# State-space and expert block on one core: zeros through GpSimd's queue, shared jobs ahead of side jobs, last state columns kept by ScalarE

**Profile.** One profiled execution on the slowest core, in us unless ns is written; L12 is line 12 of the kernel. 1 busy time (PEld: TensorE's weight loads), 2 busy tenths in 40 slices (PEclk: granted clock), 3 DMA queues, 4 the chain that ended last, 5 costly groups with the idle time before them and its releaser, 6 DMA issues.

```text
span 1499.3 us, 19578 instructions
## 1 busy us (share of the span) xinstructions
PE 1167.6 (78%) x5708; PEld 866.9 (58%) x5708; DVE 1311.4 (87%) x1773; ACT 943.6 (63%) x1454; POOL 934.4 (62%) x724
## 2 busy tenths in 40 slices
PE   3703788778888789879988989799879988988730
PEld 2301456445555467668676767677667766767620
DVE  6208889798987999999999999999999999999746
ACT  1302654535445457888879888887888889769400
POOL 0000478798877666876667767776877777677700
PEclk9855799999999999999999999999999999999865
DMA  9799244556545456766667656666666667567488
GB/s 343 225 221 211 70 142 152 192 190 200 169 155 195 139 167 214 232 201 230 198 221 232 213 201 246 203 207 223 231 202 234 195 218 230 188 234 247 146 275 293
DMA packets 138984, 310.52 MB, mean 207 GB/s; under 512 B 13872, under 2 KB 74944, under 8 KB 138752
## 3 DMA queue, kind: packets, MB, share of 16 engines
q1 hardware_dynamic: 98848, 248.35, 50.4%
q10 hardware_dynamic: 29472, 32.05, 8.6%
q0 software_dynamic: 10560, 28.90, 5.0%
HBM read 243.59 MB, written 65.65 MB: 206 GB/s over the span
## 4 chain that ended last, share of the span: by engine, by line
PE 28%; DVE 21%; issue 17%; POOL 15%; ACT 11%; ACTq 3%; DMA 3%; DVEq 1%; POOLq 0%; SPq 0%
POOL scanbuf L1087 10%; DVE scanbuf L1154 7%; DVE y L1143 6%; PE fh L560 5%; PE fh L649 5%; PE y L690 4%; POOL slot_inputs L1071 3%; ACTq L788 3%; ACT L809 3%; ACT scanbuf L886 3%; PE po L631 2%; PE po L593 2%; PE fh L671 2%; DVE region L1164 2%; PE po L582 1%
## 5 line engine op out<-in xcount | busy, mean ns | idle before, releaser
L1087 POOL TENSOR_TENSOR scanbuf<-scanbuf,spreadbuf 128x1024 f32<-128x1024 f32 x256 | 602.4, 2353 | 286.1 <-DVE y L1143 280.6
L886 ACT ACTIVATE scanbuf<-region,am 128x512 f32<-128x512 f32 x512 | 340.2, 715 | 222.7 <-DVE scanbuf L1154 171.1
L1154 DVE TENSOR_TENSOR_SCAN scanbuf<-scanbuf,state,y 128x512 f32<-128x512 f32 x384 | 468.8, 1261 | 0.0
L1143 DVE TENSOR_TENSOR y<-region,spreadbuf 128x512 f32<-128x512 f32 x512 | 357.1, 741 | 0.0
L690 PE MATMUL y<-ident,scanbuf 128*128 128x128 f32 x2048 | 282.7, 283 | 90.5 <-POOL scanbuf L1087 89.7
L690 PEld LDWEIGHTS y<-ident,scanbuf 128*128 128x128 f32 x2048 | 241.6, 146 | 143.3 <-POOL scanbuf L1087 123.6
L649 PE MATMUL fh<-moebuf,wp 128*128 128x256 f32 x992 | 252.3, 400 | 32.8 <-ACT moebuf L892 30.3
L649 PEld LDWEIGHTS fh<-moebuf,wp 128*128 128x128 f32 x992 | 191.7, 200 | 84.3 <-ACT moebuf L892 40.8
L1093 POOL DMA_INDIRECT expert_outputs<-moebuf,iy x124 | 156.1, 1259 | 24.4 <-issue 18.5
L1077 POOL COPY state<-scanbuf 128x2 f32<-128x2 f32 x192 | 57.2, 298 | 154.8 <-DVE scanbuf L1154 154.1
L1154 DVE TENSOR_TENSOR_SCAN scanbuf<-scanbuf,y 128x512 f32<-128x512 f32 x128 | 148.5, 1200 | 0.3 <-ACT scanbuf L886 0.3
(11 more groups left out here) (135 smaller groups left out, 1454.7 us busy)
## 6 DMA issues: line engine op xcount, KB each, us to landing
spreadbuf<-bc_rows SPq DMA_DIRECT2D x256, 512.0 KB, 4.8
wp<-in_packs SPq DMA_DIRECT2D x62, 514.0 KB, 5.3
slot_inputs<-zero ACTq DMA_DIRECT2D x4, 3983.5 KB, 43.6
moebuf<-slot_inputs SPq DMA_DIRECT2D x62, 257.0 KB, 5.3
wp<-in_packs SPq DMA_DIRECT2D x62, 257.0 KB, 4.9
region<-expert_outputs ACTq DMA_DIRECT2D x24, 512.0 KB, 5.8
partial_sums<-xa SPq DMA_DIRECT2D x16, 512.0 KB, 5.9
xa<-partial_sums SPq DMA_DIRECT2D x16, 512.0 KB, 5.4
```

Of the source, the lines that this page charges most:

```text
L886: e = sa.activation(dA[q % DAR][:, i, :], delta[:, d, :], ACT.Exp, scale=am[:, at:at + 1])
L1087: gp.tensor_tensor(hC[q % 3], h[q % 3], Cb[k % 2], ALU.mult).then_inc(s_hC, 1)
L1143: dv.tensor_tensor(dBu[i][:, :], du[:, d, :], Bb[k % 2][:, i, :], ALU.mult).then_inc(s_dBu, 1)
L1154: dv.tensor_tensor_scan(h[q % 3][:, i, :], dA[q % DAR][:, i, :], dBu[i][:, :], 0.0 if first else state[:, at:at + 1], ALU.mult, ALU.add).t ...
```

**Timings so far.**

| what | before |
|---|---|
| median of three runs | 1504.88 us |
| the profiled execution's own time | 1501.14 us |
| its span | 1499.3 us |
| PE, DVE, ACT, POOL busy | 1167.6, 1311.4, 943.6, 934.4 us |
| DVE busy, 400 to 500 us (with the shared expert) | 86.60 of 100 us |
| DVE busy, 800 to 900 us | 99.94 of 100 us |
| DVE busy, 80 to 120 us | 4.21 of 40 us |

**Task.**

```python
xn = layernorm(x)                                  # x: 2 x 2048 x 256, float32
x_, res = split(xn @ W_in)                         # 512 channels each
u = silu(conv(x_) + conv_b)                        # 4 taps along the tokens
delta, Bm, Cm = split(u @ W_x)                     # 64, 16 and 16 wide
delta = softplus(delta @ W_dt + b_dt)
state = exp(delta * A) * state + delta * Bm * u    # for each token, 512 channels x 16 states
y = (sum_n(state * Cm) + u * D) * silu(res)
mamba = y @ W_out
top-3 of 15 experts per token, weights renormalised:
    routed = sum_k w_k * (fc2_e(gelu(g_e) * xh_e * mult_e) + fc2_b_e)
shared = s_fc2(gelu(gs) * xs * s_mult) + s_fc2_b   # 512 wide, all tokens
out = x + mamba + routed + shared
```

**Patch.** Three things change. The zeros of `x_slots` are written by 18 DMAs issued by GpSimd, from a contiguous run of seven zero rows in the buffer of `gated`, once the four quarters of x have landed; before, ScalarE issued four, of a single row broadcast 31 times, after the last logits. On TensorE the shared expert's job of a step comes before the side job of that step, and VectorE's addition of the output projection comes at the end of its step. The last column of a state is kept by ScalarE, one step behind, and each scan waits until the column of three steps earlier is kept.

```diff
+    ZR = ND * TC // ROW
-        zero = sb("zero", [P, ROW])
-        gated = sb("gated", [P, ND, TC])
+        gatedbuf = sb("gatedbuf", [P, ND * TC])
+        gated = gatedbuf[:, :].rearrange("p (d t) -> p d t", d=ND)
+        zero = gatedbuf[:, 0:ZR * ROW].rearrange("p (r d) -> p r d", d=ROW)
+        fills = [(lo, min(ZR, ROWS - lo)) for lo in range(0, ROWS, ZR)]
...
# TensorE, in the loop: this block now stands before the side jobs, was behind them
+                sc, step = shared_at(s)
+                if step in (0, 1):
+                    shared_in(sc, 2 * step, 0)
+                    shared_in(sc, 2 * step + 1, 0)
+                elif step in (2, 3):
+                    shared_in(sc, 2 * step - 4, 1)
+                    shared_in(sc, 2 * step - 3, 1)
+                elif step is not None:
+                    shared_out(sc, step // 2 - 2, step % 2)
...
# ScalarE
-            def zero_fill(first, rows):
-                sa.dma_start(slots_by_p[:, first:first + rows, :], zero[:, :].unsqueeze(1).to_broadcast([P, rows, ROW]))\
-                    .then_inc(s_zf, 16)
...
+                if c == 0 and d == 0:
+                    sa.wait_ge(s_zf, len(fills) * 16)
                 sa.activation(gated[:, d, :], po[:, :], ACT.Copy).then_inc(s_sv, 1)
...
+            def keep(q):
+                c, p, g, d, k = place(q)
+                at = d * N + g * NS
+                sa.wait_ge(s_h, 2 * q + 2)
+                sa.activation(state[:, at:at + NS], h[q % 3][:, :, TC - 1], ACT.Copy).then_inc(s_st, 1)
...
             copy_logits(NC - 1)
-            sa.wait_ge(s_init, INIT)
-            for i in range(4):
-                zero_fill(i * (ROWS // 4), ROWS // 4)
             for j in range(ND):
                 silu_u(0, j)
...
                     decay(s + LEAD)
+                if s > 0 and (s - 1) // 32 % CPB != CPB - 1:
+                    keep(s - 1)
...
# GpSimd
-            gp.memset(zero[:, :], 0.0).then_inc(s_init, 1)
+            gp.memset(gatedbuf[:, :], 0.0).then_inc(s_init, 1)
...
             gp.sem_inc(s_ga, CR)
+            for i in range(4):
+                gp.wait_ge(s_xq[i], 16)
+            gp.wait_ge(s_init, INIT)
+            slots_by_p = x_slots.rearrange("(p r) d -> p r d", p=P)
+            for lo, n in fills:
+                gp.dma_start(slots_by_p[:, lo:lo + n, :], zero[:, 0:n, :]).then_inc(s_zf, 16)
...
-                        gp.wait_ge(s_zf, 4 * 16)
+                        gp.wait_ge(s_zf, len(fills) * 16)
...
-                if q // 32 % CPB != CPB - 1:
-                    keep(q)
                 read_out(q)
...
# VectorE
                 first = c % CPB == 0
-                if not first:
-                    dv.wait_ge(s_st, kept(q - 32))
+                at_least(dv, s_st, kept(q - 3))
...
+            dv.wait_ge(s_init, INIT)
             dv.wait_ge(s_lgf, NC)
...
-                elif r in (5, 7) and c > 0:
-                    add_out(c - 1, r // 2 - 2)
...
                         make_du(c + 1, 1)
+                if r in (5, 7) and c > 0:
+                    add_out(c - 1, r // 2 - 2)
```

More of the change, by code:

```diff
@@ L745, in _ @@
                     step_project(c + 1, 1)
[L746 to L754, removed]
                 if tile_at(s, 0) is not None:
@@ L783, in _ @@
             sa.activation(dev[:, :], var[:, :], ACT.Sqrt).then_inc(s_sd, 1)
-            slots_by_p = x_slots.rearrange("(p r) d -> p r d", p=P)
-            def zero_fill(first, rows):
-                sa.dma_start(slots_by_p[:, first:first + rows, :], zero[:, :].unsqueeze(1).to_broadcast([P, rows, ROW]))\
-                    .then_inc(s_zf, 16)
             def copy_xnT(c):
@@ L1073, in spread @@
                                           stage[j][:, t, :], None).then_inc(s_sc[j], 16)
[L1074 to L1077, removed]
             def read_out(q):
```

**Effect.** The kernel now needs 2.6% less time.

The changed kernel takes 1465.99 us (median of four runs, 1461.88 to 1468.96) against 1504.24 us (four runs, 1502.89 to 1508.22) before: a ratio of 0.974, 95% interval 0.9709 to 0.9771, so 38 us less. The profiled execution took 1464.95 us, its span is 1463.1 us.

What follows compares the result with a forecast made beforehand. ScalarE's stream order was taken to bind the prologue and VectorE the loop. The sum was 1504.9 - 36 (fills) - 6 (order) + 2 (keeper) = 1465 us, range 1449 to 1483.

Steps and rivals of the forecast that it cites:

- Where the path was: Prologue: ScalarE's stream order binds; without the fills the chain to the first scan can start up to 47 us earlier.
- The share given back: Prologue: fills started once x has landed share DMA capacity with the first projections' loads; 11 us lost, 36 us remain.
- the capacity argument: Prologue: the fills' 16 MB take 46 us of the whole DMA capacity, shared with constants, packs and stored rows.
- 343 GB/s: Prologue: rate of other transfers in the stretch where the fills now start, used to price their 16 MB at 46 us.
- The order: Loop: shared products ahead of the side jobs take 6 us off VectorE's 37.5 us of waiting.
- the fear that the wait would partly come back: Loop: only 6 of 37.5 us saved, since some waits are on the gelu chain or return in the side jobs.
- The keeper: Loop: ScalarE's copies, 46 us in all, fit its idle time, but the scan's tighter wait loses 2 us.
- bursts of other work on ScalarE ahead of the copy: Loop: bursts of gelu, SiLU and table loads sometimes show through the scan's tighter wait; 2 us lost.

**Why the prediction came true, and where its terms were off.**

The prediction was 1465 us, and the changed kernel took 1465.99 us, 38.3 us less than before. Below, "the loop" is the stretch from VectorE's first pair of scans to its last.

The main cause of the 38 us is that ScalarE no longer issues the zeros between the last logits and the SiLU of chunk 0, ahead of everything that leads to the first scan. Before, this held it for 47.8 us; the first scan started at 153.4 us, and after the change at 123.8 us, both times 43.3 us behind ScalarE's first table load after the logits. With the fills' part of the change made alone, the first scan came at 123.3 us and the kernel took 1472.99 us instead of 1509.46. The second cause is the new order, the shared expert's jobs first on TensorE and the output addition last on VectorE: made alone it shortened the loop from 1258.5 to 1248.2 us and the kernel from 1509.46 to 1495.79 us. Which of its two moves did it wasn't separated; VectorE's wait for TensorE's shared products fell from 37.5 to 22.2 us.

- **Where the path was.** The prediction read from 47.27 us of idle time on ScalarE, with routing and the first scan behind it, that up to 47 us could go. That is so: with GpSimd issuing the fills at 40.4 us instead of 17.0, after the normalised rows were stored, the first scan came at 106.9 us, 46.5 earlier than before.
- **The share given back was mis-sized.** The prediction estimated that the zeros, now beside the loads and stores of the front, would give back 11 us and leave 36. Measured were 17.9 us: the first copy of chunk 0's projection waited 20.25 us for a store of normalised rows, and before 2.37 us. The net was 29.6 us. The prediction named constants, packs and stored rows as what would be late, and the stores were: between 15 and 65 us the zeros had 59.5% of the DMA engines and a 512 KB store took 34.6 instead of 5.5 us. The constants came second; TensorE's product for that copy had waited 3.84 us for one and was done some 5 us late. The 11 us didn't follow from the capacity argument, though, and its 343 GB/s were what the other transfers happened to move there and not the most that the engines can: with the zeros among them they moved 412 GB/s, at which the 16.3 MB are 40 us and not 46. That nearly all of the loss could be had back by a later start the prediction didn't see: with it the kernel took 1449.62 us. The step to take would have been to ask for each store in that stretch who waits for it, and since when.
- **Who gets the engines.** The zeros' packets carried 6.4 KB on average (12.36 MB in 1926) and SyncE's 2.2 KB (7.16 MB in 3185). The Trainium skill, page "DMA: Bandwidth & Descriptors", section "Queues, rings and completion order", has each DMA engine take turns between queues packet by packet. The trace agrees where both queues had work throughout: from 24 to 53 us 1380 packets of the zeros and 1376 of SyncE's queue went through, 8.78 against 2.87 MB, 72.4 against 25.3% of the engines.
- **The form of the fills was overlooked.** The prediction priced only the move to another queue. With seven-row contiguous fills left on ScalarE at the old place, the hold fell from 47.8 us in the trace of before to 21.7 us, and the kernel took 1480.25 us against 1511.08. That is 30.8 us, where the fills moved to GpSimd in the same form gave 36.5. So most of what the move gains is to be had without moving anything.
- **The order was mis-sized, to the other side.** Of 37.5 us of waiting for the shared products, the prediction took 6 off. The wait fell by 12.1 us in the changed kernel and by 15.3 us with the order alone, and the loop became 9.7 and 10.3 us shorter. So the fear that the wait would partly come back was right in kind and too large: with the order alone a third of it did. Of VectorE's other waits the one for ScalarE's 1 + exp in the next chunk's softplus grew most, from 3.1 to 6.1 us with the order alone and to 6.4 us in the changed kernel.
- **The keeper was about right.** The copy of the last columns by ScalarE was predicted to lose 2 us. Alone it cost 3.4 us (ratio 1.0023, 1.0006 to 1.0041); put back on GpSimd in the changed kernel, the loop was 0.8 us shorter and the whole took 1463.00 us, 3.0 less, with overlapping ranges. GpSimd's 57 us of copies were off the path, as ScalarE's new 0.20 us copies mostly are. The way that was predicted, bursts of other work on ScalarE ahead of the copy, isn't shown: the profile lists no wait of VectorE on these copies.
- **The tail wasn't in the sum.** From the last scan to the end it took 3.1 us more. Over eight traces, with and without each part, this stretch took between 87.3 and 90.7 us. The three kernels in which ScalarE keeps the columns have the three longest, 89.8 to 90.7 us, and the other five have 87.3 to 89.4 us. With one trace each and no run made for it, the cause stays open.

The terms were 36, 6 and -2, a sum of 40; the traces show 29.6, 9.7 for order and keeper together, and -3.1 for the tail, a sum of 36.2, and the medians 38.3. That the time lay within a microsecond of the forecast is luck: 6.4 us too much at the front and 5.7 us too little in the loop cancelled, and so, in part, did the tail and the 2.1 us by which the medians lie further apart than the two profiled executions. The three parts made alone multiply to 0.9765 x 0.9911 x 1.0023 = 0.970, against 0.974 measured together; the 5 us by which the old fills were longer in the traces of the single parts are 0.3% and would fill most of that difference.

**What to carry to other kernels.**

A DMA issue is not free for the engine that issues it: here four of them held ScalarE for 47.8 us, and everything behind them in its stream waited. So issue bulk work from an engine that has nothing to do then, and try long, contiguous pieces: with these the same bytes held ScalarE for 21.7 us. Moving a large transfer earlier into a full stretch delays the small transfers that others wait for; let it start behind the last of these, which here was worth another 16 us with one changed wait. When two jobs of an engine compete in a step, put first the one that the binding engine waits for, and expect only part of that wait back: here some 10 of 15 us.

**What the runs showed of the hardware that wasn't expected.**

- The same 16 MB of zeros from ScalarE's queue went at 224 GB/s as rows of 1028 bytes broadcast from one source row, and at 416 GB/s as pieces of seven contiguous rows.
- Issue times on ScalarE's queue ranged widely: under 1 us for the first of the four fills of 3983.5 KB, 9.1 us for the second and 18.9 and 19.0 us for the last two, 1.27 us for one of 899.5 KB in wide rows, and 0.33 us for a store of 512 KB. SyncE's issue of one and the same load of 512 KB took 0.43 us in the changed kernel and 1.26 us beside ScalarE's wide fills. On GpSimd the 18 wide fills took 9.87 us to issue, 0.55 us each.
- Between GpSimd's queue and SyncE's the DMA engines shared out packets evenly, 1380 to 1376 from 24 to 53 us, so that the queue with packets of 6.4 KB got 72.4% of the time and the other 25.3%.
- The time for which the old fills held ScalarE differed by chip or set of runs, 47.8 against 52.9 to 53.1 us, which is about the 5.2 us by which the kernel before differed between the first two sets of runs.
- TensorE's granted clock fell to 0.50, its lower level of 1.2 GHz, from 75 us on in the kernel before, where it had stood idle behind the fills; from 65 to 75 us, where it now works throughout, it is 1.00, and 0.61 before.
